# Experts' stage of a recurrent attention block: second product split around next tokens' work, loads moved in time and to another queue

## What was changed

Seven things change. (1) At next tokens' steps the second product is issued in two parts, before and behind transposes or logits; VectorE's addition moves behind the hidden work, and ScalarE's copy behind the second activation. (2) ScalarE issues the weight loads of steps 4 to 127, with semaphores of their own; GpSimd keeps the first four. (3) Tokens and routing rows of quarters 2 and 3 are issued behind step 12 of the quarter before, no longer at that quarter's beginning. (4) The loads of residuals for the first two tiles of quarters 1 to 3 wait for the same step, behind the two outputs left of the quarter before. (5) The last division of the attention is made in two halves, and the first late output projection waits for the first half alone. (6) At the start, the two rows lnwbc and lnbbc come after the second tile of tokens and nwbc after the third, each group with a semaphore. (7) A one-column Silu stands ahead of the experts' stage on ScalarE. Cut: declarations of semaphores, and the waits on rows in the second batch's normalisation.

```diff
@@ -102,6 +102,11 @@
...
     return [i - 7] if 8 < i <= 14 else []
+def next_tokens(b, fl):
+    return b + 1 < NB and fl < NQ * NF and fl % 8 in (4, 6)
@@ -494,10 +503,11 @@
...
                     e.dma_start(out=xt[0][i % 7], in_=x_h[0, 128 * i:128 * (i + 1), :]).then_inc(x_ld[i % 7], 16)
-                    if i == 0:
-                        for n, dst in enumerate((lnwbc, lnbbc, nwbc)):
-                            e.dma_start(out=dst, in_=rows_h[n, :].partition_broadcast(128)).then_inc(c_rows, 16)
+                    if i == 1:
+                        for n, dst in enumerate((lnwbc, lnbbc)):
+                            e.dma_start(out=dst, in_=rows_h[n, :].partition_broadcast(128)).then_inc(c_ln, 16)
                     if i == 2:
+                        e.dma_start(out=nwbc, in_=rows_h[2, :].partition_broadcast(128)).then_inc(c_rows, 16)
                         e.dma_start(out=bqk, in_=bqk_h).then_inc(c_bqk, 16)
@@ -582,24 +592,29 @@
...
             e.wait_ge(d_mm, 2 * NT * (b + 1))
+            def put_out(i):
+                e.wait_ge(z_f, NT * b + i + 1)
+                e.dma_start(out=out_h[b, 128 * i:128 * (i + 1), :], in_=xf[i % 3]).then_inc(out_st[i % 3], 16)
             for i in range(NT):
                 tc = i // 4
-                if i >= 2:
-                    e.wait_ge(z_f, NT * b + i - 1)
-                    e.dma_start(out=out_h[b, 128 * (i - 2):128 * (i - 1), :], in_=xf[(i - 2) % 3]
-                                ).then_inc(out_st[(i - 2) % 3], 16)
+                if i % 4 == 0 and tc >= 1:
+                    put_out(i - 2)
+                    put_out(i - 1)
+                    e.wait_ge(h_act, 2 * (NFQ * b + NF * tc + 12))
+                    if tc + 1 < NQ:
+                        e.wait_ge(rr_s, NQ * b + tc)
+                        tokens_in(tc + 1)
+                        routing_in(tc + 1)
+                if i % 4 >= 2:
+                    put_out(i - 2)
                 e.dma_start(out=sf[i % 2], in_=ssp[b, i]).then_inc(sf_ld[i % 2], 16)
...
                 e.dma_start(out=xf[i % 3], in_=x_h[b, 128 * i:128 * (i + 1), :]).then_inc(xf_ld[i % 3], 16)
-                if i % 4 == 3 and tc < 2:
-                    e.wait_ge(rr_s, NQ * b + tc + 1)
-                    tokens_in(tc + 2)
-                    routing_in(tc + 2)
-            for i in range(NT - 2, NT):
-                e.wait_ge(z_f, NT * b + i + 1)
-                e.dma_start(out=out_h[b, 128 * i:128 * (i + 1), :], in_=xf[i % 3]).then_inc(out_st[i % 3], 16)
+            put_out(NT - 2)
+            put_out(NT - 1)
         for n in range(3):
@@ -652,6 +667,8 @@
...
                         e.wait_ge(t_mm, 2 * i - 2)
+                    if i == 0:
+                        e.wait_ge(c_rows, 16)
                     e.tensor_tensor(nx_buf(0, i), xt[0][i % 7], nwbc, ALU.mult).then_inc(l_nx, 1)
@@ -710,9 +727,9 @@
...
                 fg = NFQ * b + fl
-                if fl >= 4:
-                    e.wait_ge(rr_mm, fg - 3)
-                e.dma_start(out=wfs[fl % 4], in_=wfb[fl % NF]).then_inc(wf_ld[fl % 4], 16)
+                if fl < 4:
+                    e.dma_start(out=wfs[fl], in_=wfb[fl]).then_inc(wf_ld[fl], 16)
                 if fl % KG == KG - 1:
@@ -890,8 +907,13 @@
...
                     e.wait_ge(wo_ld, 16 * (b + 1))
-                if n % 8 == 0:
+                if n == LATE:
+                    e.wait_ge(a_half, 3 * (b + 1))
+                    e.wait_ge(a_fin, 2 * NU * (b + 1) - 1)
+                elif n % 8 == 0:
                     e.wait_ge(a_fin, 2 * NU * b + NU + NPAIR * (n // 8 + 1))
+                if n == LATE + 4:
+                    e.wait_ge(a_fin, 2 * NU * (b + 1))
                 take(e, rot["D", b, n])
@@ -957,6 +979,30 @@
...
+            def second(wl, ks):
+                g, tt = wl // KG, wl % KG
+                r = rot["O", b, wl]
+                last = g % 8 == 7
+                if ks[0] == 0:
+                    e.wait_ge(h_cmb, KG * (NFQ // KG * b + g + 1))
+                    e.wait_ge(w2_ld[g % 2], 16 * (NFQ // KG // 2 * b + g // 2 + 1))
+                    if last:
+                        e.wait_ge(rr_s, NQ * b + g // 8 + 1)
+                    take(e, r)
+                for k in ks:
+                    for h in range(2):
+                        mm = e.matmul(pair(r)[:, 512 * h:512 * (h + 1)],
+                                      comb[g % 2][:, 512 * k + 128 * tt:512 * k + 128 * (tt + 1)],
+                                      w2s[g % 2][:, D * k + 512 * h:D * k + 512 * (h + 1)],
+                                      start=(k == 0), stop=(k == KG - 1 and not last))
+                if ks[-1] == KG - 1:
+                    if last:
+                        for h in range(2):
+                            mm = e.matmul(pair(r)[:, 512 * h:512 * (h + 1)], rrs[:, 128 * tt:128 * (tt + 1)],
+                                          b2c[:, 512 * h:512 * (h + 1)], start=False, stop=True)
+                    mm.then_inc(o_mm, 1)
             for fl in range(NFQ + LAG):
@@ -964,7 +1010,10 @@
...
                     w = wfs[fl % 4]
-                    e.wait_ge(wf_ld[fl % 4], 16 * (NF * b + fl // 4 + 1))
+                    if fl < 4:
+                        e.wait_ge(wf_ld[fl], 16 * (b + 1))
+                    else:
+                        e.wait_ge(wf_later[fl % 4], 16 * ((NF - 1) * b + fl // 4))
                     take(e, r)
@@ -986,28 +1035,10 @@
...
                     mm.then_inc(rr_mm, 1)
+                split = next_tokens(b, fl)
                 if fl >= LAG:
-                    wl = fl - LAG
-                    g, tt = wl // KG, wl % KG
-                    r = rot["O", b, wl]
-                    last = g % 8 == 7
-                    e.wait_ge(h_cmb, KG * (NFQ // KG * b + g + 1))
-                    e.wait_ge(w2_ld[g % 2], 16 * (NFQ // KG // 2 * b + g // 2 + 1))
-                    if last:
-                        e.wait_ge(rr_s, NQ * b + g // 8 + 1)
-                    take(e, r)
-                    for k in range(KG):
-                        for h in range(2):
-                            mm = e.matmul(pair(r)[:, 512 * h:512 * (h + 1)],
-                                          comb[g % 2][:, 512 * k + 128 * tt:512 * k + 128 * (tt + 1)],
-                                          w2s[g % 2][:, D * k + 512 * h:D * k + 512 * (h + 1)],
-                                          start=(k == 0), stop=(k == KG - 1 and not last))
-                    if last:
-                        for h in range(2):
-                            mm = e.matmul(pair(r)[:, 512 * h:512 * (h + 1)], rrs[:, 128 * tt:128 * (tt + 1)],
-                                          b2c[:, 512 * h:512 * (h + 1)], start=False, stop=True)
-                    mm.then_inc(o_mm, 1)
+                    second(fl - LAG, range(2 if split else KG))
                 if fl < NFQ:
@@ -1018,12 +1049,13 @@
...
                         low_rank_in(tc + 1)
-                    if b + 1 < NB:
-                        if fl % 8 == 4:
-                            transposes(b + 1, fl // 8)
-                        if fl % 8 == 6:
-                            logits(b + 1, fl // 8)
+                if split:
+                    if fl % 8 == 4:
+                        transposes(b + 1, fl // 8)
+                    else:
+                        logits(b + 1, fl // 8)
+                    if fl >= LAG:
+                        second(fl - LAG, range(2, KG))
@@ -1153,6 +1185,18 @@
...
+            e.activation(lnt[:, 0:1], gw[:, 0:1], AF.Silu)
+            def sums_begin(wl):
+                ro = rot["O", b, wl]
+                e.wait_ge(o_mm, NFQ * b + wl + 1)
+                if wl == 0:
+                    late_stored(e, b)
+                if wl >= NF:
+                    e.wait_ge(z_f, NT * b + 4 * (wl // NF - 1) + wl % KG + 1)
+                e.activation(outacc[wl % KG], pair(ro), AF.Copy).then_inc(pair_free[ro[0]], 2)
             for fl in range(NFQ + LAG):
@@ -1162,20 +1206,22 @@
...
                 wl = fl - LAG
-                if 0 <= wl < NFQ and wl // KG % 8 == 0:
-                    ro = rot["O", b, wl]
-                    e.wait_ge(o_mm, NFQ * b + wl + 1)
-                    if wl == 0:
-                        late_stored(e, b)
-                    if wl >= NF:
-                        e.wait_ge(z_f, NT * b + 4 * (wl // NF - 1) + wl % KG + 1)
-                    e.activation(outacc[wl % KG], pair(ro), AF.Copy).then_inc(pair_free[ro[0]], 2)
+                first_sums = 0 <= wl < NFQ and wl // KG % 8 == 0
+                if first_sums and not next_tokens(b, fl):
+                    sums_begin(wl)
                 if fl < NFQ:
...
                     e.activation(silu[1], pair(r)[:, 0:512], AF.Silu).then_inc(pair_free[r[0]], 1)
+                if first_sums and next_tokens(b, fl):
+                    sums_begin(wl)
+                if 1 <= fl and fl + 3 < NFQ:
+                    if fl == 1:
```

(55 more changed lines are left out.)

## The program it belongs to

```python
xn = layernorm(x)
# attention: a second layernorm, 16 heads of 64, q and k of unit length
state = q
for _ in range(2):
    att = softmax(einsum('bqhd,bkhd->bqhk', state, k))
    state = einsum('bqhk,bkhd->bqhd', att, v)
s = xn + state.reshape(B, S, H) @ Wo + bo
# experts: nx = rmsnorm(xn), the two best of 8 experts for each token
h1 = nx @ w1.T + 2 * (nx @ a1[e]) @ b1[e]
h3 = nx @ w3.T + 2 * (nx @ a3[e]) @ b3[e]
act = silu(h1) * h3
out = sum_e weight[e] * (act @ w2.T + 2 * (act @ a2[e]) @ b2[e])
result = x + s * silu(out)
```

## Where the time went without the edit

| quantity | value |
|---|---|
| time, median of 3 runs | 4410.86 us |
| lowest of the runs | 4408.28 us |
| profiled execution's own time | 4400.59 us |
| its span (core 7, the slowest) | 4399.0 us |
| spans of the 8 cores | 4371.2 to 4399.0 us |
| TensorE busy | 4146.3 us (94%) |
| VectorE, ScalarE, GpSimd busy | 66%, 59%, 14% |
| mean granted TensorE clock of the cores | 0.991 to 0.994 |
| chain that ended last | TensorE 80%, ScalarE 7%, VectorE 5%, DMA 3% |
| second product, L1002 | 2048 matmuls, 483.7 us |
| VectorE's addition to the sums, L1564 | 224 times, mean 1224 ns |
| experts' weights (wfb), issue to landing | 256 loads, median 4.7 us |

### Its profile

One profiled execution on the slowest core, in us unless ns is written; L12 is line 12 of the kernel. 1 busy time (PEld: TensorE's weight loads), 2 busy tenths in 40 slices (PEclk: granted clock), 3 DMA queues, 4 the chain that ended last, 5 costly groups with the idle time before them and its releaser, 6 DMA issues.

```text
span 4399.0 us, 66561 instructions; the slowest of 8 cores (4371.2 to 4399.0 us)
## 1 busy us (share of the span) xinstructions
PE 4146.3 (94%) x19200; PEld 1618.0 (37%) x19200; DVE 2886.7 (66%) x4122; ACT 2602.0 (59%) x2952; POOL 633.2 (14%) x780
## 2 busy tenths in 40 slices
PE   5999999999998999899999999999999999999998
PEld 3322222333333444444443222223333344444443
DVE  7455555778885666667644555656777767666666
ACT  5799989999962222222227999899999621212121
POOL 3333322100001111111112222211000010000010
PEclk9999999999999999999999999999999999999999
DMA  6356822001235463745430000010002244646453
GB/s 164 46 72 77 97 25 53 15 25 54 84 109 154 139 203 133 209 144 186 134 119 8 11 6 11 1 39 1 25 30 68 94 157 141 194 135 195 134 188 124
DMA packets 108996, 418.33 MB, mean 95 GB/s; under 512 B 16048, under 2 KB 16048, under 8 KB 98608
## 3 DMA queue, kind: packets, MB, share of 16 engines
q0 software_dynamic: 62176, 287.68, 25.0%
q1 hardware_dynamic: 46480, 126.38, 9.7%
HBM read 418.04 MB, written 72.88 MB: 112 GB/s over the span
## 4 chain that ended last, share of the span: by engine, by line
PE 80%; ACT 7%; DVE 5%; issue 4%; DMA 3%; POOL 0%; DVEq 0%; ACTq 0%; SPq 0%; POOLq 0%
PE ps L971 19%; PE ps L863 18%; PE ps L848 10%; PE ps L1002 9%; PE ps L843 7%; ACT r L1125 7%; PE ps L787 4%; DMA r<-wfb 3%; PE ps L900 3%; PE ps L986 2%; PE ps L977 2%; PE ps L1017 2%; PE ps L775 1%; PE ps L795 1%; DVE r L1564 1%
## 5 line engine op out<-in xcount | busy, mean ns | idle before, releaser
L1125 ACT ACTIVATE r<-ps 128x1024 bf16<-128x1024 f32 x2048 | 1965.3, 1030 | 184.1 <-PE ps L863 91.8
L863 PE MATMUL ps<-r 128*128 128x512 bf16 x4096 | 1186.6, 382 | 12.1 <-DVE r L1384 11.4
L971 PE MATMUL ps<-r 128*128 128x512 bf16 x4096 | 936.1, 382 | 74.8 <-DVE r L1568 35.3
L1163 ACT ACTIVATE r<-ps 128x512 f32<-128x512 f32 x256 | 153.1, 598 | 831.4 <-PE ps L977 827.6
L848 PE MATMUL ps<-r 128*128 128x512 bf16 x2048 | 607.4, 378 | 22.2 <-ACT r L1125 19.2
L971 PEld LDWEIGHTS ps<-r 128*128 128x128 bf16 x4096 | 400.4, 98 | 563.6 <-issue 96.1
L863 PEld LDWEIGHTS ps<-r 128*128 128x128 bf16 x4096 | 339.7, 97 | 465.5 <-issue 186.4
L715 POOL DMA_DIRECT2D r<-wfb x256 | 135.2, 528 | 2438.6 <-PE ps L986 1541.5
L1002 PE MATMUL ps<-r 128*128 128x512 bf16 x2048 | 483.7, 379 | 1.6 <-DVE r L1539 1.6
L843 PE MATMUL ps<-r 64*128 64x512 bf16 x2048 | 400.9, 384 | 47.1 <-ACT r L1125 40.8
L1397 DVE RECIPROCAL r<-r 128x512 f32<-128x512 f32 x128 | 428.3, 3346 | 0.0
(11 more groups left out here) (140 smaller groups left out, 3771.8 us busy)
## 6 DMA issues: line engine op xcount, KB each, us to landing
r<-wfb POOLq DMA_DIRECT2D x256, 608.0 KB, 4.7
r<-w2b POOLq DMA_DIRECT2D x64, 1024.0 KB, 7.4
r<-x SPq DMA_DIRECT2D x88, 512.0 KB, 7.5
wfb<-wf POOLq DMA_DIRECT2D x32, 608.0 KB, 9.4
r<-ssp SPq DMA_DIRECT2D x32, 512.0 KB, 10.3
out<-r SPq DMA_DIRECT2D x32, 512.0 KB, 4.4
ssp<-r SPq DMA_DIRECT2D x24, 512.0 KB, 3.7
w2b<-w POOLq DMA_DIRECT2D x8, 1024.0 KB, 21.3
```

The lines of the kernel that those rows point to most:

```text
L863: mm = e.matmul(acc[h], v[:, c, 64 * h:64 * h + 128], att[t % 4][:, 512 * h:512 * (h + 1)], start=(c == 0), stop=(c == NT - 1))
L971: e.matmul(pair(r)[:, 512 * br:512 * (br + 1)], w[:, D * br + 128 * c:D * br + 128 * (c + 1)], nx[n][:, :, c, :], start=(c == 0), stop=False)
L1125: e.activation(att[t % 4], pair(r), AF.Exp).then_inc(pair_free[r[0]], 2)
```

## A guess before measuring

TensorE, busy 94% of the span, was taken to set the time, so only its idle time and low clock could be won. 22 + 12 + 27 + 3 + 4 = 68 us; predicted 4345 us, range 4310 to 4385 us.

## Measured

Run time went down by 0.65%.

| | before | changed |
|---|---|---|
| median of the undisturbed runs | 4409.57 us (4408.28 and 4410.86 us; two more runs disturbed) | 4379.85 us (four runs) |
| ratio, with 95% interval | | 0.9935 [0.9915, 0.9954] |
| profiled execution's own time | 4400.59 us | 4379.14 us |
| its span, slowest core | 4399.0 us (core 7) | 4377.5 us (core 1) |
| mean of the 8 cores' spans | 4389.4 us | 4371.4 us |

The kernel is faster by 0.65%, some 29 us; 66 us were forecast.

The account below looks back on a forecast made before the run.

Parts of the forecast that it names:

- Pair waits: TensorE's 27 waits for VectorE to free a pair, 35.3 us, nearly all in the first batch; about 27 us go.
- Waits for weights: Experts' stage, quarters: TensorE waits 34.8 us in eight goes for expert weights; 22 us counted as won.
- most of this should go: Mid-quarter issue of tokens and routing removes most of the 34.8 us weight waits; two of eight, at stage entry, stay.
- ScalarE has room: Experts' stage: ScalarE can take the weight issues, being busy 51 of 207 us.
- The strongest way to the other side: Crowd moves to mid-quarter, ScalarE issues weights later: longer waits and low clock at six places, 10 us each; 4430 us.
- The clock: Granted clock is lower after each weight wait, 0.98 over a 207 us quarter; half of 24 us, 12 us, won.
- Start and division: Fewer rows and one tile less ahead of first tokens win 3 us; halved last division turns 7.7 into about 4 us.

## Afterwards

### Why the prediction was half right

The time forecast was 4345 us, 66 us below the kernel before; measured were 0.9935 [0.9915, 0.9954] of it, 29 us. (The terms of the forecast add up to 68 us.) The direction and the main source of gain were right, the sum was not. The main cause of the gain is the split of the second product around next tokens' work, with the orders that go with it. A kernel with all else of the change but that ran at 1.0002 [0.9988, 1.0015] of the kernel before. What kept the gain at 29 us is two things: longer waits for expert weights, 42.3 us on the mean of the cores where there had been 27.4 us, and 18 short waits, fourteen of them of 1.16 us, where there had been one of 0.4 us; they came with VectorE's order.

- **Pair waits, forecast 27 us: right in kind, too small.** TensorE had waited 35.3 us in 27 goes for VectorE to free a pair; 3.3 us are left, 32 us gone, and 4.7 us of waits for ScalarE with them. I had set only four matmuls and one addition against the waits. Against the same kernel with the orders undone, the split with VectorE's addition in its old place at all other steps is worth 0.9905 against 1.0002, some 43 us; 41 us of it stand in the rows, 28.6 us at the pairs, 4.7 us for ScalarE and 8 us for weights.
- **A cost not in the sum.** The diff moved VectorE's addition ahead of the output's multiply and add at all steps without next tokens' work, too. The addition waits for TensorE's sum, and the two output operations of 1.22 us each then stand on the path to the next low-rank product. Those waits rose from 5.4 to 23.6 us over the two batches. With the addition put back behind the output operations they fell to 6.6 us and the median to 4368.4 us, 11 us lower. This lay open in the diff; I read the move as one at next tokens' steps alone.
- **Waits for weights, forecast 22 us less: wrong in sign, 15 us more.** The step that failed was "with the tokens and routing issued in mid-quarter most of this should go". The transfers crowd at mid-quarter as they did at the quarter's beginning, with four residual loads bound to the same step. Residual loads issued early brought the mean of the waits from 42.3 to 27.2 us and the ratio to 0.9900 [0.9872, 0.9929], which overlaps the 0.9935 [0.9915, 0.9954] of the change; tokens and routing without them still left waits of 10.2 and 8.5 us in the second batch. With tokens, residuals and outputs back at their old places and ScalarE still the issuer the waits were 35.8 us. Kernels that issue the loads alike differ by as much, so that a cost of the move by itself is not shown; that it won none of the 22 us is. Of the 15 us, 5 us came at the entries of the two experts' stages, where nothing of the crowd was moved to.
- **The issuer.** I wrote that ScalarE has room, because it is busy 51 of 207 us. It has the room, but its place in the step is late: behind the second activation the issue comes 1.6 us after GpSimd's. With all weights issued by GpSimd, and nothing else changed, the mean of the waits fell from 42.3 to 29.0 us. That the issuer matters is shown; that the lateness is the reason is not. In the second batch the waits behind the entry fell from 19.7 to 5.5 us and the loads landed 5 us sooner as well, while in the first batch the waits grew from 10.5 to 14.0 us although each load was issued earlier. The strongest way to the other side named both causes, the crowd that moves and the later issue. Longer waits did come, 15 us in all and not six of 10 us with their low clock.
- **The clock, forecast 12 us: not gained.** Since the waits stayed, so did the dips. The granted clock over the same quarter of 207 us is 0.98 before and after. After a wait of 11.29 us the next 16 matmuls took 6.20 us instead of 3.62 us. The Trainium skill, TensorE: Matmul & The Clock Gate, Part 1, tells of such a gate that lets fewer pulses through when the engine has not been busy; the trace agrees: with the residual loads early, the first matmuls behind a wait of 10.2 us ran at a granted clock of 0.50.
- **Start and division, forecast 3 + 4 us: about right.** The waits for the first transposes went from 30.4 to 22.3 us, and the first similarity matmul starts at 149.8 us instead of 152.5 us: of 8 us at the first tokens 2.7 us reach the attention, as new waits of 4.7 us for a pair that ScalarE frees, ahead of the first tokens' logits, take back the larger part. The wait ahead of the late projections fell by 2.7 us. The first matmul of the experts' stage starts at 1312.7 us instead of 1318.6 us, 6 us in all.

The account, in waits of the two slowest cores: 32 + 5 us of pair waits, 6 us at the first transposes and 3 us ahead of the late projections won, 46 us; 18 us at the low-rank product, 10 us for weights and 5 us for the first logits given back, 33 us. With smaller ones, 9 us won, that makes 22 us beside 21.5 us between the two spans.

### What to carry to other kernels

A reordering on an in-order engine has to be followed through every step that runs the moved line, not only those for which it was moved: write down what each instruction now precedes and what it waits for. A burst of transfers moved in time is still a burst: before moving it, count what falls due beside it while the stream that must not wait lives on its buffers, here three steps of 6.5 us. And an engine that has idle time is not yet a good place to issue a load: look at the moment in its program at which the issue stands, here 1.6 us later, and try both issuers, because the waits here changed by far more than that, and not the same way in both batches.

### What the hardware showed that I had not expected

The four routing transfers of 256 KB each landed after a median of 22.0 to 24.4 us, when 1 MB of tokens issued just ahead of them landed in 7.9 us. They read few rows of DRAM out to many partitions. They were not varied here, so it is not shown that they are what fills the engines; it is the next thing to try.

ScalarE's queue takes an issue in 0.33 us where GpSimd needs 0.53 us, and the median of all its weight loads lands in 4.2 us against 4.7 us. The waits for weights are longer with it all the same: around the next quarter's tokens, the second batch's loads landed after 21.1 and 18.0 us from ScalarE's queue and after 16.1 and 12.9 us from GpSimd's.
